# First attention of an audio tower on one Trainium2 core: the mixed values stored by place modulo eight, with 59 tensor_scalar writes for each batch element in place of 11 tensor_tensor writes

## The chip, the cores and the metric

The kernel runs on one core of one Trainium2 chip. The metric is the device time of one execution in microseconds (us). The core has TensorE (PE; its weight loads are a row of their own, PEld), VectorE (DVE), ScalarE (ACT), GpSimd (POOL) and the DMA queues of SyncE (SP). PE computes `stationary.T @ moving`: it first loads the stationary operand from SBUF, then streams the moving one, and writes to PSUM.

## The reference

The network is a convolution with batch norm, then two attentions, the second with a mixture of experts behind it. The change is in the first attention only, which in short is

```
def _L0_attn_ref(x, Wq, Wk, Wv, Wlt):           # x: 16 x 496 x 128, H = 8 heads, e = 64
    q = jnp.einsum('bsd,hde->bhse', x, Wq)
    k = jnp.einsum('bsd,hde->bhse', x, Wk)
    v = jnp.einsum('bsd,hdf->bhsf', x, Wv)
    s_a = jnp.einsum('bhie,bhje->bhij', k, q) / e
    attn = jax.nn.softmax(s_a, axis=-1)
    ax = jnp.einsum('bhtf,bhit->bhfi', v, attn)
    a_x = ax.transpose(0, 2, 1, 3).reshape(b, d, h * s)
    a_flat = a_x.reshape(-1, h * d)
    out = a_flat @ Wlt
    return out.reshape(b, s, d)
```

The two reshapes carry no transposition. For one batch element the mixed values form a 128 x 3968 table (feature f by place h*496 + i), and that table, read flat, is cut into rows of 1024 for the product with `Wlt` (1024 x 128).

## The kernel before

**Stages.** Batch norm and a first layer norm come first. Then the first attention runs over 16 batch elements b and 8 heads h; then the second attention, and the experts at the end. All stages run after each other in the order in which each engine's program is written. Nothing is scheduled by a tool; engines meet by semaphores only.

**One head of the first attention** (`row1`, in the PE program and in the DVE and ACT programs under the same name). With n = 8b + h, PE issues: `maxima(n)`, four products of queries and keys (L474), after a wait for the low parts of the operands (semaphore `x_lo`); `project` of head h+1 (L447 to L449), after a wait for `y_lo`; the first two pieces of `mix` of the head before (L501); `turn_max` (L481); more pieces of `mix`; `scores` (L488, L489); the last piece of `mix`. DVE does for the same n: two row maxima (L1137), `keep_max` (L1118), the `keep_group` calls that are due for the head before, `low_parts(n + 1)` (L1103 writes `xa` and increments `x_lo`, L1104 writes `yb` and increments `y_lo`), and after it the groups that close with the last piece. At h = 6 `split_z1` follows (L1095, L1097), for which PE waits before the projection at h = 7. ACT makes the high parts (L847 to L850) and the exponentials (L855).

**mix and its groups.** The 3968 places of one batch element are cut into 31 segments w of 128 places. Segment w holds places 128w to 128w + 127 on the partitions, and the 128 features and one column for the sum of the weights in the free dimension, so `mix` writes 129 columns. Three segments make a group q in one PSUM bank, w // 3 = q; there are 11 groups, the last with one segment only. Two banks alternate. `keep_group(b, q)` on DVE waits for `seg_made`, takes the reciprocals of the three sums (L1110, into `rden`), multiplies (L1113, into the SBUF tile `mixed`), and increments `seg_kept`. Before it writes the first segment of group q, PE waits until group q-2 is kept.

Heads 0 to 7 close these groups: 0; 1; 2; 3 and 4; 5; 6; 7 and 8; 9 and 10. Each is kept while the next head is worked on. So DVE's keep_group calls stand in row1 at h = 1, 2, 3, 5 and 6 (one group each), at h = 4 and h = 7 (two groups each, both ahead of `low_parts`), and at h = 0 of the next batch element (group 9 ahead of `low_parts`, group 10 of one segment behind it).

**The output projection.** `mixed` is 128 x 3968. Value f of segment w stands at column 31 f + w. That is the flat order in which the reference cuts rows: row s of the product takes columns 8s to 8s + 7, column 8s + c with block c of `wlt`. At h = 0 of the next batch element, behind the last piece of mix, `project_out` (L512) waits until all 11 groups are kept. It then issues 4 x 8 matmuls with a stationary operand of 124 columns of `mixed` at a step of 8 elements (32 bytes), and 128 columns of `wlt` as the moving operand. `values(b, 0)` to `values(b, 7)` (L447 to L449) follow on PE, whose banks are those of the groups; DVE stands at `end1` (L1127), which waits for the product.

An fp32 matmul of this kind shows in the trace as two records on PE and two on PEld. So the 512 matmuls of L512 are 1024 records.

Of the kernel before, what the change touches and what calls it, by code (L numbers as in the profile page):

```python
# [12 lines left out]
ALU = mybir.AluOpType  # L13
# [6 lines left out]
B, T, FIN, D, TAPS = 16, 500, 80, 128, 5  # L20
KIN = 96
S = T - TAPS + 1
NT = 4
R = S // NT
H1, E1 = 8, 64
# [4 lines left out]
SEG = H1 * S // 128  # L30
# [38 lines left out]
def offset(h):  # L69

    return (h * S) % 128


def pieces(h):


    first = h * S // 128
    n = (offset(h) + S + 127) // 128
    return [(first + c, 128 * c, c > 0 or offset(h) == 0, c < n - 1 or (h + 1) * S % 128 == 0)
            for c in range(n)]  # L80


class Steps:
# [22 lines left out]
def tower(nc, xt, conv_w, att1_w, att2_w, rows_w, moe_w, pads, consts, routed, out):  # L106
    with ExitStack() as whole:
        def sem(name):
            return whole.enter_context(nc.semaphore(name))

        def sb(name, shape, dt=F32, ctx=whole):
            return ctx.enter_context(nc.sbuf_tensor(name, shape, dt))
# [47 lines left out]
        a1 = ExitStack()  # L160
# [3 lines left out]
        wlt = sb("wlt", [128, H1, D], ctx=a1)  # L164
# [3 lines left out]

        xa, xb, ya, yb = ([sb(f"{n}{i}", [128, S], F32R, ctx=a1) for i in range(2)] for n in ("xa", "xb", "ya", "yb"))
        val = sb("val", [R, NT, H1, D + 1], ctx=a1)  # L170
        mixed = sb("mixed", [128, D * SEG], ctx=a1)
        raw = mixed[:, 0:A_WLT]
        rden = sb("rden", [128, (SEG + 2) // 3, 3], ctx=a1)
        a1.close()
# [55 lines left out]
        px, py, po = ps[:, 4, :], ps[:, 5, :], [ps[:, 6, :], ps[:, 7, :]]  # L230
# [6 lines left out]
        def tiles(bank, w=D):  # L237
            return bank[0:R, 0:NT * w].rearrange("p (t n) -> p t n", t=NT)
# [18 lines left out]
        pads_zero, seg_made, seg_kept, head_mixed, lt_made, h2_kept, z2_ready, z2_turned, z2_kept = (sem(n) for n in (  # L257
            "pads_zero", "seg_made", "seg_kept", "head_mixed", "lt_made", "h2_kept", "z2_ready", "z2_turned", "z2_kept"))
# [76 lines left out]
        def parts(h):  # L335
            n = len(pieces(h))
            return 2, n - 1, n

        def groups_in(h, a, b):

            return [w // 3 for w, _, _, last in pieces(h)[a:b] if last and (w % 3 == 2 or w == SEG - 1)]
# [52 lines left out]
        def _(pe):  # L394
# [98 lines left out]
            def mix(b, h, first, last):  # L493
                todo = pieces(h)
                for w, col, opens, closes in todo[first:last]:
                    bank, at = po[w // 3 % 2], w % 3 * (D + 1)
                    if opens and w % 3 == 0 and w >= 6:

                        pe.wait_ge(seg_kept, b * NSEG_GROUPS + w // 3 - 1)
                    for t in range(NT):  # L500
                        mm = pe.matmul(bank[:, at:at + D + 1], prob[h % 2][:, t, col:col + 128], val[:, t, h, :],  # L501
                                       start=opens and t == 0, stop=closes and t == NT - 1)
                    if closes and (w % 3 == 2 or w == SEG - 1):
                        mm.then_inc(seg_made, 1)

            def project_out(b):

                pe.wait_ge(seg_kept, (b + 1) * NSEG_GROUPS)
                for t in range(NT):
                    for c in range(H1):  # L510
                        a = H1 * R * t + c
                        mm = pe.matmul(tiles(py)[:, t, :], mixed[:, a:a + H1 * (R - 1) + 1:H1], wlt[:, c, :],  # L512
                                       start=c == 0, stop=c == H1 - 1)
                mm.then_inc(lt_made, 1)

# [6 lines left out]
            def row1(b, first):  # L522


                for h in range(H1):
# [29 lines left out]
                    if h == 0:  # L555
                        if not first:
                            project_out(b - 1)
                        for i in range(8):
                            values(b, i)
# [8 lines left out]
            pe.wait_ge(pads_zero, B * H1)  # L568
            mix(B - 1, H1 - 1, 0, 9)
            project_out(B - 1)  # L570
            pe.wait_ge(x_lo, B * H1 + 1)
            pe.wait_ge(y_lo, B * H1 + 1)
# [410 lines left out]
        def _(dve):  # L983
# [96 lines left out]
            with dve.Fori(0, B // 2) as i:  # L1080
                for k in range(2):
# [4 lines left out]
                    for t in range(NT):  # L1086
                        last = dve.tensor_scalar(z1t[k][:, t, :], resid[:, bass.ds(b, 1), t * D:(t + 1) * D].rearrange("p a n -> p (a n)"),
                                                 ln1_mv[:, bass.ds(b, 1), 2 * t:2 * t + 1].rearrange("p a n -> p (a n)"),
                                                 ln1_rb[:, bass.ds(b, 1), t:t + 1].rearrange("p a n -> p (a n)"),
                                                 ALU.subtract, ALU.mult)  # L1090
# [15 lines left out]
            def keep_group(b, q):  # L1106
                n = min(3, SEG - 3 * q)
                src = po[q % 2][:, 0:n * (D + 1)].rearrange("p (j n) -> p j n", j=n)
                dve.wait_ge(seg_made, b * NSEG_GROUPS + q + 1)
                step.did(dve.reciprocal(rden[:, q, 0:n], src[:, :, D]))  # L1110
                step.wait()
                dst = mixed[:, :].rearrange("p (f w) -> p w f", w=SEG)[:, 3 * q:3 * q + n, :]
                dve.tensor_tensor(dst, src[:, :, 0:D], rden[:, q, 0:n].unsqueeze(2).broadcast_to([128, n, D]),  # L1113
                                  ALU.mult).then_inc(seg_kept, 1)

            def keep_max(rows_, bank, dst, b_h, turned, kept):
                dve.wait_ge(turned, b_h + 1)
# [13 lines left out]
            def row1(b, first):  # L1131
                for h in range(H1):
                    n, mixes = b * H1 + h, h > 0 or not first
                    last_b, last_h = (b, h - 1) if h else (b - 1, H1 - 1)
                    for half in range(2):
                        dve.wait_ge(s_made, 2 * n + half + 1)
                        dve.tensor_reduce(mx1[:, 64 + 2 * half:66 + 2 * half], sc[0:R, 2 * half:2 * half + 2, 0:S],  # L1137
                                          AX.X, ALU.max).then_inc(max_done, 1)
                    keep_max(slice(64, 64 + NT), py, xb[h % 2], n, max_turned, max_kept)
                    if mixes:  # L1140
                        for q in groups_in(last_h, 0, parts(last_h)[1]):
                            keep_group(last_b, q)
                    low_parts(n + 1, (h + 1) % 2)
                    if mixes:
                        for q in groups_in(last_h, *parts(last_h)[1:]):
                            keep_group(last_b, q)
                    if h == H1 - 2:

                        split_z1(b + 1)
                    if h == 0 and not first:  # L1150
                        end1(b - 1)
# [8 lines left out]
            for q in groups_in(H1 - 1, 0, 9):  # L1160
                keep_group(B - 1, q)
# [451 lines left out]
```

## Time and profile before

| | us |
|---|---|
| median of 3 runs | 2526.69 |
| lowest and highest | 2521.1, 2529.13 |
| the profiled execution's own time | 2524.14 |
| its span, first to last instruction | 2522.3 |
| PE busy | 2351.8 (93%) |
| PEld busy | 1900.2 (75%) |
| DVE busy | 1545.8 (61%) |
| ACT busy | 1200.7 (48%) |
| POOL busy | 402.7 (16%) |

The span is what the profile covers; the execution's own time is 1.84 us longer. The page gives a line for each group of instructions with its busy time (the time in which at least one of them is under way) and the mean duration of one. Where durations overlap, count times mean is more than the busy time, and busy time over count is the pace.

### The profile page before, as it was taken

What the parts mean: (1) busy time and instruction counts of PE and PEld (TensorE: products, weight loads), DVE (VectorE), ACT (ScalarE), POOL (GpSimd) and SP (SyncE); (2) the same over time, 40 slices, a digit from 0 to 9 for tenths busy, and PEclk for the clock granted to TensorE, in tenths of its full rate; (3) what the DMA queues carried; (4) which work ended last, traced back from release to release, by engine and by line L of the source; (5) the groups of instructions that cost most, each with busy time, mean ns of one, the idle gap of its engine ahead of it and who ended that gap; (6) DMA issues with size and microseconds to landing.
All of it is one profiled execution on the core that took longest, in us unless ns stands there. A gap on an engine that the chain in (4) does not pass through costs nothing.

```text
span 2522.3 us, 41988 instructions
## 1 busy us (share of the span) xinstructions
PE 2351.8 (93%) x13937; PEld 1900.2 (75%) x13937; DVE 1545.8 (61%) x3081; ACT 1200.7 (48%) x1751; POOL 402.7 (16%) x602
## 2 busy tenths in 40 slices
PE   8689999999999999999999997999999999995797
PEld 3378988899889989988988895666666565663786
DVE  1565665565557555755575556778778678774333
ACT  2454444444445443544454434666566565562343
POOL 1000000000000000000000001133233233233344
PEclk9689999999999999999999998999999999997898
DMA  3000000000000000000000000000000000001774
GB/s 111 0 1 1 1 0 0 0 0 0 0 0 0 0 0 0 0 0 0 0 0 0 0 0 1 1 17 8 8 16 8 8 16 8 8 16 46 240 228 133
DMA packets 25717, 55.31 MB, mean 22 GB/s; under 512 B 10198, under 2 KB 10204, under 8 KB 25552
## 3 DMA queue, kind: packets, MB, share of 16 engines
q1 hardware_dynamic: 13392, 41.42, 5.3%
q0 software_dynamic: 11712, 12.37, 1.9%
q10 hardware_dynamic: 576, 1.06, 0.1%
q8 instruction: 20, 0.33, 0.1%
q14 instruction: 17, 0.14, 0.0%
HBM read 40.10 MB, written 15.68 MB: 22 GB/s over the span
## 4 chain that ended last, share of the span: by engine, by line
PE 70%; DVE 15%; issue 7%; DMA 4%; POOL 3%; ACT 1%; DVEq 1%; POOLq 0%; SPq 0%; ACTq 0%
PE ps L501 22%; PE ps L512 10%; DVE mx L1205 5%; PE ps L488 5%; PE ps L474 5%; PE ps L489 5%; PE ps L447 3%; DMA out<-y,xr 3%; PE ps L409 3%; PE ps L449 3%; PE ps L448 3%; PE ps L629 2%; PE ps L613 2%; PE ps L614 2%; PE ps L481 1%
## 5 line engine op out<-in xcount | busy, mean ns | idle before, releaser
L501 PE MATMUL ps<-val,prob 124*128 124x129 f32 x4864 | 606.0, 275 | 0.2 <-ACT prob L855 0.2
L501 PEld LDWEIGHTS ps<-val,prob 124*128 124x128 f32 x4864 | 591.9, 192 | 18.4 <-ACT prob L855 0.4
L1137 DVE TENSOR_REDUCE mx<-ps 124x2 f32<-124x992 f32 x256 | 292.9, 1186 | 141.8 <-PE ps L474 141.8
L855 ACT ACTIVATE prob<-ps 124x992 f32<-124x992 f32 x256 | 243.4, 998 | 250.2 <-PE ps L489 250.2
L1205 DVE TENSOR_REDUCE mx<-ps 124x2 f32<-124x992 f32 x258 | 294.2, 1180 | 3.7 <-PE ps L598 1.7
L1412 POOL MEMSET prob<- 124x64 f32 (+6 forms) x224 | 70.1, 313 | 1410.8 <-PE ps L481 1394.3
L914 ACT ACTIVATE prob<-ps 124x992 f32<-124x992 f32 x256 | 246.6, 993 | 75.8 <-PE ps L614 73.6
L512 PE MATMUL ps<-wlt,mixed 128*124 128x128 f32 x1024 | 240.7, 397 | 10.9 <-DVE mixed L1113 10.9
L512 PEld LDWEIGHTS ps<-wlt,mixed 128*124 128x124 f32 x1024 | 237.7, 328 | 13.9 <-DVE mixed L1113 13.9
L613 PE MATMUL ps<-qb,kb 128*124 128x496 f32 x512 | 211.1, 412 | 24.8 <-DVE mx L1205 15.7
L488 PE MATMUL ps<-xb,yb 68*124 68x496 f32 x512 | 210.1, 410 | 0.8 <-DVE xb L1118 0.8
L873 ACT COPY val<-ps 124x512 f32<-124x512 f32 x128 | 75.1, 587 | 268.9 <-PE ps L449 261.5
L489 PE MATMUL ps<-xa,ya 128*124 128x496 f32 x512 | 198.4, 387 | 0.0
L614 PE MATMUL ps<-qa,ka 128*124 128x496 f32 x512 | 198.0, 387 | 0.0
L613 PEld LDWEIGHTS ps<-qb,kb 128*124 128x124 f32 x512 | 94.4, 184 | 92.2 <-issue 39.3
L847 ACT CAST xa<-ps 64x496 fp32r<-64x496 f32 x129 | 73.0, 566 | 188.2 <-PE ps L449 188.2
L1127 DVE TENSOR_TENSOR toks<-toks,ps 124x512 f32 (+1 forms) x16 | 11.0, 688 | 243.9 <-PE ps L512 243.9
L1118 DVE TENSOR_TENSOR xb<-ps,cst 4x496 fp32r<-4x496 f32 x128 | 86.0, 672 | 115.7 <-PE ps L481 115.7
L598 PE MATMUL ps<-ka,qa 128*124 128x496 f32 x516 | 151.6, 416 | 2.4 <-DVE kb L1192 2.4
L474 PE MATMUL ps<-ya,xa 128*124 128x496 f32 x512 | 146.8, 409 | 3.2 <-DVE xa L1103 3.2
L1113 DVE TENSOR_TENSOR mixed<-ps,rden 128x384 f32<-128x384 f32 (+1 forms) x176 | 144.7, 822 | 6.1
L1118 DVE TENSOR_TENSOR qb<-ps,cst 4x496 fp32r<-4x496 f32 x128 | 85.8, 670 | 66.2 <-PE ps L603 41.9
(184 smaller groups left out, 3687.6 us busy)
## 6 DMA issues: line engine op xcount, KB each, us to landing
we<-in_moe_w SPq DMA_DIRECT2D x39, 578.0 KB, 4.8
xr<-routed SPq DMA_DIRECT2D x39, 258.0 KB, 4.1
toks<-in_xt SPq DMA_DIRECT2D x4, 750.0 KB, 9.5
routed<-pad SPq DMA_DIRECT2D x5, 258.0 KB, 4.1
out<-y,xr POOLq DMA_INDIRECT x78, 3.7
routed<-pad ACTq DMA_DIRECT2D x4, 258.0 KB, 4.3
mixed<-in_att_w SPq DMA_DIRECT2D x1, 1024.0 KB, 19.2
routed<-pay,place_i POOLq DMA_INDIRECT x64, 4.2
```

The lines of the kernel that those rows point to most:

```text
L474: mm = pe.matmul(sc[0:R, t, 0:S], xa[k][:, t * R:(t + 1) * R], ya[k][:, :], start=True, stop=True)
L488: pe.matmul(sc[0:R, t, 0:S], yb[k][0:E1 + NT, tok], xb[k][0:E1 + NT, :], start=True, stop=False)
L489: mm = pe.matmul(sc[0:R, t, 0:S], ya[k][:, tok], xa[k][:, :], start=False, stop=True)
L501: mm = pe.matmul(bank[:, at:at + D + 1], prob[h % 2][:, t, col:col + 128], val[:, t, h, :], start=opens and t == 0, stop=closes and t == N ...
L512: mm = pe.matmul(tiles(py)[:, t, :], mixed[:, a:a + H1 * (R - 1) + 1:H1], wlt[:, c, :], start=c == 0, stop=c == H1 - 1)
L613: pe.matmul(dst, kb[g][:, tok], qb[j][:, :], start=True, stop=False)
L614: mm = pe.matmul(dst, ka[g][:, tok], qa[j][:, :], start=False, stop=True)
L855: act.activation(prob[h % 2][:, 2 * half:2 * half + 2, offset(h):offset(h) + S], sc[0:R, 2 * half:2 * half + 2, 0:S], ACT.Exp, scale=1.0 / ...
L914: act.activation(prob2[j][:, 2 * half:2 * half + 2, :], pair[PAIR[use + half]][0:R, :, 0:S], ACT.Exp, scale=float(E2) ** -0.5).then_inc(ex ...
L1118: dve.tensor_tensor(dst[rows_, :].rearrange("p (t n) -> p t n", t=NT), bank[rows_, 0:R].unsqueeze(1).broadcast_to([NT, NT, R]), cst[rows_, ...
L1137: dve.tensor_reduce(mx1[:, 64 + 2 * half:66 + 2 * half], sc[0:R, 2 * half:2 * half + 2, 0:S], AX.X, ALU.max).then_inc(max_done, 1)
L1205: dve.tensor_reduce(mx[:, 2 * half:2 * half + 2], pair[PAIR[use + half]][0:R, :, 0:S], AX.X, ALU.max).then_inc(max2_done, 1)
```

## The change

`mixed` gets another order (and 64 columns more). Value f of segment w has the flat place i = 31 f + w, as before. It is now stored at column 496 (7 - c) + i // 8 with c = i % 8, so that the 124 columns that one matmul of the projection loads are adjacent.

For one segment, the eight features f = 8a + r (r = 0 to 7) fall into eight classes c. `by_class(w)` gives for a segment the one or two runs of r for which the columns follow one regular pattern: m = w % 8 + 1 values of r, and the 8 - m others (none if m is 8). Each run is one tensor_scalar on DVE with the segment's reciprocal as its per-partition scalar: it reads m x 16 elements from PSUM, the innermost 16 at a step of 8 elements (32 bytes), and writes them at a step of 31 elements (124 bytes), the m rows 500 elements apart. A group of three segments has 5 or 6 of these; group 10 has two. Together they are 59 instructions for each batch element instead of 11. The written elements are the same in number, 3968 on each partition.

```
+def by_class(w):
+
+    e, m = w // 8, w % 8 + 1
+    low = (0, m, (8 - m) * S + e)
+    return [low] if m == 8 else [low, (m, 8 - m, 4 * m + e - 1)]
...
-        mixed = sb("mixed", [128, D * SEG], ctx=a1)
+        mixed = sb("mixed", [128, D * SEG + 64], ctx=a1)
...
-                        a = H1 * R * t + c
-                        mm = pe.matmul(tiles(py)[:, t, :], mixed[:, a:a + H1 * (R - 1) + 1:H1], wlt[:, c, :],
+                        a = S * (H1 - 1 - c) + R * t
+                        mm = pe.matmul(tiles(py)[:, t, :], mixed[:, a:a + R], wlt[:, c, :],
                                        start=c == 0, stop=c == H1 - 1)
...
-                dst = mixed[:, :].rearrange("p (f w) -> p w f", w=SEG)[:, 3 * q:3 * q + n, :]
-                dve.tensor_tensor(dst, src[:, :, 0:D], rden[:, q, 0:n].unsqueeze(2).broadcast_to([128, n, D]),
-                                  ALU.mult).then_inc(seg_kept, 1)
+                for j in range(n):
+                    for r, m, at in by_class(3 * q + j):
+
+                        dst = mixed[:, at:at + (S + 4) * m].rearrange("p (r x) -> p r x", r=m)[:, :, 0:SEG * 15 + 1:SEG]
+                        last = dve.tensor_scalar(dst, src[:, j, 0:D].rearrange("p (a r) -> p r a", r=H1)[:, r:r + m, :],
+                                                 rden[:, q, j:j + 1], None, ALU.mult)
+                last.then_inc(seg_kept, 1)
```

The order of PE's instructions stays. DVE's queue at h = 4, where two groups are kept between `keep_max` and `low_parts`, reads before (`xb` is the tile of `keep_max`, `xa` and `yb` those of `low_parts`):

```order
L1118 TENSOR_TENSOR xb<-ps,cst 4x496
L1110 RECIPROCAL rden<-ps 128x3
L1113 TENSOR_TENSOR mixed<-ps,rden 128x3x128
L1110 RECIPROCAL rden<-ps 128x3
L1113 TENSOR_TENSOR mixed<-ps,rden 128x3x128
L1103 TENSOR_TENSOR xa<-ps,xa 64x496
L1104 TENSOR_TENSOR yb<-ps,ya 64x496
```

and on the same engine at the same place in the changed kernel, whose line numbers are 7 to 11 higher:

```order
L1117 RECIPROCAL rden<-ps 128x3
L1123 TENSOR_SCALAR mixed<-ps,rden 128x2x16
L1123 TENSOR_SCALAR mixed<-ps,rden 128x6x16
L1123 TENSOR_SCALAR mixed<-ps,rden 128x3x16
L1123 TENSOR_SCALAR mixed<-ps,rden 128x5x16
L1123 TENSOR_SCALAR mixed<-ps,rden 128x4x16 x2
L1117 RECIPROCAL rden<-ps 128x3
L1123 TENSOR_SCALAR mixed<-ps,rden 128x5x16
L1123 TENSOR_SCALAR mixed<-ps,rden 128x3x16
L1123 TENSOR_SCALAR mixed<-ps,rden 128x6x16
...
L1110 TENSOR_TENSOR xa<-ps,xa 64x496
```

Twelve tensor_scalar instructions stand there where two tensor_tensor instructions stood, ahead of the instruction that PE's next `maxima` waits for.

## Rows read from the trace of the kernel before

**Rows 1.** Busy time of each engine in the first attention, 155 to 1521 us.

```profile
core 0: us, PE busy (x) PEld busy (x) DVE busy (x) ACT busy (x) POOL busy (x), PEclk, DMA share, GB/s
155.00:1521.00 1366.00, 1350.20 (x8474) 1225.45 (x8473) 817.10 (x1400) 610.46 (x900) 69.92 (x223) 1.00 0.00 0
```

**Rows 2.** Groups by form, 200 to 1300 us: shapes, count | busy us, mean ns | idle.

```profile
L501 PE MATMUL ps<-val,prob 124*128 124x129 f32 x3889 | 484.9, 275 | 0.0
L501 PEld LDWEIGHTS ps<-val,prob 124*128 124x128 f32 x3888 | 473.4, 192 | 14.5
...
L512 PE MATMUL ps<-wlt,mixed 128*124 128x128 f32 x832 | 195.6, 397 | 8.8 <-DVE mixed L1113 8.8
...
L512 PEld LDWEIGHTS ps<-wlt,mixed 128*124 128x124 f32 x832 | 193.1, 328 | 11.3 <-DVE mixed L1113 11.3
...
L1032 DVE TENSOR_SCALAR ln_out<-toks,ln_mv,ln_r 124x128 f32 x52 | 14.5, 342 | 0.5
...
L1019 DVE BATCH_NORM_STATS2 ln_st<-toks 124x6 f32 x52 | 11.4, 282 | 2.0 <-DVE toks L1127 1.9
```

**Rows 3.** The output projection's records in the whole trace.

```profile
L512 PE MATMUL ps<-wlt,mixed x1024: 340/394/497, 220.5 to 1515.9; 128*124 128x128 f32 x171
```

**Rows 4.** PE's timeline, one batch element: start, length, instructions, idle before.

```profile
676.85 1.16 PE L474 MATMUL ps<-ya,xa 128*124 128x496 f32 x4
...
701.53 1.15 PE L474 MATMUL ps<-ya,xa 128*124 128x496 f32 x4
...
718.70 0.39 PE L447 MATMUL ps<-z_lo,w_hi 128*128 128x496 f32 x1
...
725.78 1.15 PE L474 MATMUL ps<-ya,xa 128*124 128x496 f32 x4
...
734.02 15.04 PE L512 MATMUL ps<-wlt,mixed 128*124 128x128 f32 x64 [0.68 <-DVE mixed L1113]
748.82 0.47 PE L447 MATMUL ps<-w_lo,z_hi 128*124 128x512 f32 x1
```

**Rows 5.** DVE's timeline, the same batch element.

```profile
675.43 0.67 DVE L1103 TENSOR_TENSOR xa<-ps,xa 64x496 fp32r<-64x496 f32 x1
...
698.23 0.85 DVE L1113 TENSOR_TENSOR mixed<-ps,rden 128x384 f32<-128x384 f32 x1
...
700.22 0.67 DVE L1103 TENSOR_TENSOR xa<-ps,xa 64x496 fp32r<-64x496 f32 x1
...
702.25 2.29 DVE L1137 TENSOR_REDUCE mx<-ps 124x2 f32<-124x992 f32 x2 [0.65 <-PE ps L474]
...
717.16 0.68 DVE L1097 TENSOR_TENSOR z_lo<-feat,z_hi 128x496 fp32r<-128x496 f32 x1
...
724.49 0.67 DVE L1103 TENSOR_TENSOR xa<-ps,xa 64x496 fp32r<-64x496 f32 x1
...
733.38 0.17 DVE L1110 RECIPROCAL rden<-ps 128x1 f32<-128x1 f32 x1 [0.32 <-PE ps L501]
733.58 0.38 DVE L1113 TENSOR_TENSOR mixed<-ps,rden 128x128 f32<-128x128 f32 x1
```

**Rows 6.** DVE's groups by form, whole span.

```profile
L1113 DVE TENSOR_TENSOR mixed<-ps,rden 128x384 f32<-128x384 f32 x160 | 138.6, 866 | 5.5
...
L1110 DVE RECIPROCAL rden<-ps 128x3 f32<-128x3 f32 x160 | 28.9, 181 | 20.2 <-PE ps L501 17.6
...
L1385 DVE TENSOR_TENSOR y<-y,xr 128x256 f32<-128x256 f32 x39 | 16.6, 425 | 1.3
...
L1212 DVE RECIPROCAL rden<-ps 124x16 f32<-124x16 f32 x33 | 8.5, 257 | 1.0
...
L1113 DVE TENSOR_TENSOR mixed<-ps,rden 128x128 f32<-128x128 f32 x16 | 6.1, 383 | 0.6
...
L1242 DVE TENSOR_TENSOR lg<-lg,lmax 124x32 f32<-124x32 f32 x17 | 3.3, 192 | 0.6
```

## The prediction, made before the changed kernel was run

> **What bounds the kernel now.** Read the busy times by stage first. In the first attention PE is busy 1350 of 1366 us at a granted clock of 1.00, which is the 2.4 GHz level, and DVE 817 of them [rows 1]. So what PE no longer does there shortens the kernel, as long as no other engine becomes late; and what DVE does more costs nothing until PE waits for it. Next read the groups by form, for the pace of PE's instructions, that is busy time over count. A record of `mix` (L501; 129 moving columns, adjacent stationary columns) takes 484.9/3889 = 0.125 us, and its weight load lasts 192 ns. A record of the output projection (L512; 128 moving columns, stationary at a step of 32 bytes) takes 195.6/832 = 0.235 us, and its load lasts 328 ns, with PEld busy all the time too [rows 2]. The two differ in nothing else that should matter. Then read the timelines, for the gaps between DVE's work and PE's: they say how much later DVE may become.
>
> **What the change gives on PE.** L512 has 1024 records [rows 3]. At the pace of L501 each takes 0.125 instead of 0.235 us: 0.110 x 1024 = 113 us, 7.1 us for each of 16 batch elements. In the timeline, the projection's 64 records of 15.04 us, with `values` directly behind [rows 4], would take about 8 us. During the projection DVE, ACT and POOL stand still, so nothing in its shadow comes to light; `end1` on DVE and `values` on PE both start behind it and move together.
>
> The Trainium skill, "Advanced Engine Details and Errata", section on memory cachelines, gives SBUF lines of 16 bytes and a penalty when each access goes to another line, which a step of 32 bytes does. By that rule, the trace agrees in that the load at this step is the slow one.
>
> **What it costs on DVE.** The trace has no tensor_scalar of this pattern, so it is put together from three terms.
>
> Slope. The tensor_tensor of L1113 takes 866 ns for 384 elements and 383 for 128: 1.89 ns an element. One that writes adjacent elements, also with a broadcast operand, takes (425 - 192)/(256 - 32) = 1.04 [rows 6]. The write at a step of 124 bytes thus costs 0.85 ns an element, and it stays. The read at a step of 32 bytes is new: nothing more at the lower end, another 0.85 at the upper (2.74). I take 1.89, the row with the same write.
>
> Fixed part. Four tensor_scalars in a row (L1032) take 342 ns for one and 4 x 279 for all, so one that follows another adds 258 ns; less 128 x 1.04 that is 125 ns, with two per-partition scalars. A BATCH_NORM_STATS2 (L1019), with none, adds (4 x 219 - 282)/3 = 198, less 133 = 65 ns [rows 2]. With one scalar I take the middle, 95. The first of a row has 342 - 258 = 84 ns more.
>
> A group with six instructions then takes 6 x 95 + 384 x 1.89 + 84 = 1380 ns, 0.51 us more than now; one with five, 0.42 more. Group 10 (two instructions, 128 elements) takes 190 + 242 + 84 = 516, 0.13 more.
>
> Where that lands. A handover from DVE to PE takes 0.06 us: L1113 ends at 733.96, PE starts at 734.02. With it, the room is:
> - h = 4 (groups 3 and 4, twelve instructions): `xa` ends at 700.89, `maxima` starts at 701.53, room 0.58. DVE is 1.02 later, so PE stands 0.44. The row maxima behind it have 0.65 of their own and move with PE.
> - h = 7 (groups 7 and 8, eleven): 725.16 to 725.78, room 0.56, 0.93 later: 0.37.
> - h = 0: group 9's 0.51 more meet 0.32 of idle time before group 10's reciprocal, and group 10 is 0.13 longer: the projection starts 0.32 later.
> - h = 1: 676.10 to 676.85, room 0.69 against 0.51; h = 6: `split_z1` ends at 717.84, its projection starts at 718.70, room 0.80 against 0.51; the other heads have 1.5 or more: nothing [rows 4, 5].
>
> Sum: 1.13 us for each batch element, 18 us in all. These are the covers that hide the rest; if a group became 0.2 us longer than taken here, each batch element would pay about 1.1 more. The wait for a free bank isn't next: group 3 is done at 699.08 [rows 5] and would be at 699.6, and the piece that needs it starts at 700.7.
>
> The Trainium skill, "Vector Engine (DVE) Microarchitecture Reference", section 5.2, has 75 ns as the fixed cost of one instruction in a row, 1.98 ns a column where all streams hop each element, and 2.50 for a destination that steps 24 words. By the first slope a group would take some 1.29 us and the whole 2424 us, by the second 1.49 us and 2442 us (estimates from that page); L1113's 1.89 for a step of 31 words lies between the page's figures for one hopping destination.
>
> **The sum.** 2524.1 (the profiled execution's own time) - 113 + 18 = 2429. The median of the runs is 2.6 above that execution: 2431.
>
> **The rivals.**
>
> *DVE's growth stays hidden.* With 65 ns fixed and 1.89 an element a group takes 1.20 us (0.33 more, 0.27 for five): 0.08 + 0.04 + 0.08 us for each batch element, 3 us in all: 2417. With 1.04 an element the cost is nil: 2414. For it: instructions without a scalar operand do follow each other at 65. Against: L1113 has paid for that write already. 18%.
>
> *The read at a step costs as the write does.* 2.74 an element: a group 570 + 1052 + 84 = 1.71 us, 0.84 more (0.74 for five). h = 4 pays 1.10, h = 7 1.02, h = 0 0.76, h = 1 0.15: 3.0 us each, 48 in all: 2462; with 125 ns fixed 66 in all: 2480. For it: both sides of the instruction step, which none of DVE's long instructions does now. Against: the two penalties may run side by side. 25%.
>
> *DVE becomes the bound, slower than before.* The reciprocals read PSUM at steps of 128 and 516 bytes, and 16 elements take 257 ns, 3 take 181 [rows 6]: 5.8 ns an element. If the step causes that, a group takes 570 + 384 x 5.8 + 84 = 2.88 us, 2.0 more. h = 4 and h = 7 pay 3.4 each, h = 0 2.3, h = 1 1.3, h = 6 1.2, the others 1.1 together: 12.8 us each, 204 in all: 2618. It decides from a group of about 2.2 us on (4.1 ns an element), where the loss for each batch element reaches 7.1 us. Against: a reciprocal may be slow in itself. The Trainium skill, "VectorE: DVE Perf Modes", says that it is an iterative division with a repeat count of 8; by that, the slope isn't the step's. 7%, and 5% for something between 2472 and 2519.
>
> *The change doesn't do what it says:* the projection's pace isn't from the step. PE then gains nothing and pays the 18: 2545. Against: the load itself is 328 against 192 ns. 3%.
>
> **How the numbers follow.** The forecast has 42%, and covers about 2420 to 2445. With the hidden case below and the case of two penalties above, the range is 2410 to 2472; it leaves out the upper part of that second case, the slower ones and little below. A difference of 0.3%, 8 us, is about what a measurement of this kernel tells from no change. Slower by more than that: 7 + 3 and a bit less for overlap, 9%; within it 2%; faster 89%.
>
> **What would show it.** In the profile of the changed kernel: L512's successor at 0.125 us a record, with a load of 192 ns, and 64 of them in 8 us; DVE's busy time in this stage up by about 11 x 0.5 us for each batch element, some 80 us; a group's tensor_scalars in 1.4 us; PE idle of about 0.4 us before `maxima` at h = 4 and 7, released by `xa`, and of 1.0 instead of 0.68 before the projection. It is wrong if PE's load stays over 300 ns, or if idle time stands before `maxima` at h = 1, 2, 3 and 5 too; then the slope is above 3 ns an element.

## The result and the profile after

The changed kernel takes 2406.1 us (median of 4 runs, 2402.1 to 2409.7) against 2524.7 us of the kernel before: a ratio of 0.953, with a 95% interval of 0.951 to 0.955. The direction was as forecast. The gain is 118.6 us where the forecast, 2431 against a median of 2526.7, had 96, and the time lies below the range (2410 to 2472).

The busy times by stage, for the first attention (columns as in [rows 1]), and the groups by form between 200 and 1200 us (columns as in [rows 2]):

```profile
155.00:1400.00 1245.00, 1230.56 (x8457) 1103.73 (x8457) 872.57 (x2147) 612.37 (x904) 69.89 (x223) 1.00 0.00 0
```

```profile
L508 PE MATMUL ps<-val,prob 124*128 124x129 f32 x3864 | 481.6, 275 | 0.0
...
L519 PE MATMUL ps<-wlt,mixed 128*124 128x128 f32 x832 | 94.3, 274 | 11.3 <-DVE mixed L1123 11.3
L519 PEld LDWEIGHTS ps<-wlt,mixed 128*124 128x124 f32 x832 | 91.8, 187 | 13.8 <-DVE mixed L1123 13.8
```

The granted clock is the same. The first record of the projection starts at 224.1 us and the last at 1403.0; before it was 220.5 and 1515.9, so 116.5 us less lie between them [rows 3]. The records of the projection in the whole trace:

```profile
L519 PE MATMUL ps<-wlt,mixed x1024: 272/273/373, 224.1 to 1403.0; 128*124 128x128 f32 x171
```

DVE's busy time in the stage went from 817 to 873 us, PE's share stays near 99%. The projection's weight load lasts 187 ns instead of 328, and its records take 94.3/832 = 0.113 us instead of 0.235 [rows 2].

PE's timeline of one batch element shows both the gain and what is paid for it (start, length, instructions, idle before):

```profile
644.06 1.05 PE L508 MATMUL ps<-val,prob 124*128 124x129 f32 x8
644.87 1.16 PE L481 MATMUL ps<-ya,xa 128*124 128x496 f32 x4
...
654.64 1.95 PE L508 MATMUL ps<-val,prob 124*128 124x129 f32 x16
656.43 0.38 PE L488 MATMUL ps<-cst,mx 124*128 124x124 f32 x2
...
660.26 1.05 PE L508 MATMUL ps<-val,prob 124*128 124x129 f32 x8
661.28 1.16 PE L481 MATMUL ps<-ya,xa 128*124 128x496 f32 x4
...
684.73 1.06 PE L508 MATMUL ps<-val,prob 124*128 124x129 f32 x8
685.67 1.15 PE L481 MATMUL ps<-ya,xa 128*124 128x496 f32 x4
...
692.18 1.05 PE L508 MATMUL ps<-val,prob 124*128 124x129 f32 x8
694.10 7.25 PE L519 MATMUL ps<-wlt,mixed 128*124 128x128 f32 x64 [0.86 <-DVE mixed L1123]
701.11 0.47 PE L454 MATMUL ps<-w_lo,z_hi 128*124 128x512 f32 x1
```

Take starts, not lengths: the records of one group overlap those of the next. The 64 records of the projection go from 694.10 to 701.11, 7.01 us. Before, they went from 734.02 to 748.82, 14.80 us [rows 4]. That is 7.79 us gained for each of 16 batch elements, 124.6 us.

A short stretch of `mix` in front of `maxima` normally takes 0.81 us from start to start (644.06 to 644.87). At h = 4 it takes 1.02 (660.26 to 661.28), at h = 7 0.94: PE stands 0.21 and 0.13 us. Before the projection it stands 0.86 instead of about 0.68 us; from the start of the last piece of mix it takes 1.92 us, 0.19 more than before. The row of before from which that is counted, with the projection at 734.02 [rows 4]:

```profile
732.29 1.05 PE L501 MATMUL ps<-val,prob 124*128 124x129 f32 x8
```

Together 0.53 us, 8.5 us over 16 batch elements. 124.6 - 8.5 = 116, and the two profiled executions differ by 2524.1 - 2408.7 = 115.5. Between the first and the last record of the projection lie 16 of its stretches and 15 of these waits, 124.6 - 8.0 = 116.6, for the 116.5 read above. The same two heads stall in each of the 16 batch elements (in the first, 0.13 and 0.12 us), and at the others the step is 0.81 us throughout.

DVE's timeline at h = 4 shows the two groups ahead of `xa`:

```profile
657.55 0.18 DVE L1117 RECIPROCAL rden<-ps 128x3 f32<-128x3 f32 x1
657.77 1.30 DVE L1123 TENSOR_SCALAR mixed<-ps,rden 128x32 f32<-128x32 f32 x6
658.93 0.17 DVE L1117 RECIPROCAL rden<-ps 128x3 f32<-128x3 f32 x1
659.14 1.25 DVE L1123 TENSOR_SCALAR mixed<-ps,rden 128x80 f32<-128x80 f32 x6
660.42 0.67 DVE L1110 TENSOR_TENSOR xa<-ps,xa 64x496 fp32r<-64x496 f32 x1
661.12 0.68 DVE L1111 TENSOR_TENSOR yb<-ps,ya 64x496 fp32r<-64x496 f32 x1
662.02 2.29 DVE L1148 TENSOR_REDUCE mx<-ps 124x2 f32<-124x992 f32 x2 [0.23 <-PE ps L481]
```

A group with six instructions takes 1.25 to 1.30 us (forecast 1.38), and the second reciprocal starts 0.14 us before the first group's last instruction ends. From the first reciprocal to `xa` it is 2.87 us; before it was 2.21, up to 700.22 [rows 5] from the row

```profile
698.01 0.18 DVE L1110 RECIPROCAL rden<-ps 128x3 f32<-128x3 f32 x1
```

So `xa` is 0.66 us later, not 1.02. PE's `maxima` starts 0.19 us after `xa` ends (661.09 to 661.28); at h = 7 it is 0.13.

### The profile page after: what moved, and what is told of

It reads as the page before. It is cut to its first block, busy times and chain, and to the rows that moved or that the text cites. A ratio compares the mean times of both kernels' runs of the same rounds, so it can differ in the third digit from the quotient of the medians.

```text
span 2406.8 us, 42756 instructions
## 1 busy us (share of the span) xinstructions
PE 2234.9 (93%) x13937; PEld 1782.4 (74%) x13937; DVE 1605.6 (67%) x3849; ACT 1200.4 (50%) x1751; POOL 402.3 (17%) x602
## 4 chain that ended last, share of the span: by engine, by line
PE 67%; DVE 17%; issue 6%; DMA 4%; POOL 3%; ACT 1%; DVEq 1%; POOLq 0%; SPq 0%; ACTq 0%
PE ps L508 22%; DVE mx L1216 6%; PE ps L481 5%; PE ps L519 5%; PE ps L495 4%; PE ps L496 4%; PE ps L454 3%; PE ps L456 3%; PE ps L455 3%; PE ps L416 3%; DMA out<-y,xr 2%; PE ps L636 2%; PE ps L620 2%; PE ps L621 2%; PE ps L488 1%
## 5 line engine op out<-in xcount | busy, mean ns | idle before, releaser
L1123 DVE TENSOR_SCALAR mixed<-ps,rden 128x16 f32<-128x16 f32 (+7 forms) x944 | 209.3, 331 | 6.6
L519 PE MATMUL ps<-wlt,mixed 128*124 128x128 f32 x1024 | 116.0, 274 | 14.2 <-DVE mixed L1123 14.2
L1497 POOL DMA_INDIRECT routed<-pay,place_i x64 | 85.0, 1329 | 256.9 <-DVE pay L1288 200.3
L519 PEld LDWEIGHTS ps<-wlt,mixed 128*124 128x124 f32 x1024 | 112.9, 187 | 17.3 <-DVE mixed L1123 17.3
```

The source lines that it names most:

```text
L519: mm = pe.matmul(tiles(py)[:, t, :], mixed[:, a:a + R], wlt[:, c, :], start=c == 0, stop=c == H1 - 1)
L1123: last = dve.tensor_scalar(dst, src[:, j, 0:D].rearrange("p (a r) -> p r a", r=H1)[:, r:r + m, :], rden[:, q, j:j + 1], None, ALU.mult)
```

## The experiments

The open question is the size of both terms: whether the projection gained more than the 113 us worked out from `mix`, and whether DVE's extra work cost less than 18 us. Two kernels do one half of the change each.

**TensorE's half alone.** On the kernel before, only the load changes; the values that it multiplies are then not those that belong together.

```
-                        a = H1 * R * t + c
-                        mm = pe.matmul(tiles(py)[:, t, :], mixed[:, a:a + H1 * (R - 1) + 1:H1], wlt[:, c, :],
+                        a = S * (H1 - 1 - c) + R * t
+                        mm = pe.matmul(tiles(py)[:, t, :], mixed[:, a:a + R], wlt[:, c, :],
```

> The kernel before, with one edit: the output projection loads adjacent columns, while VectorE still writes in the old order (so the product mixes the wrong values). No cost on VectorE, so this is the gain on TensorE alone. Theory A (what the timelines of both kernels say: a stretch of 64 records goes from 14.80 to 7.01 us, 7.79 us for each of 16 batch elements): 125 us less than before, about 2400. Theory B (the prediction's step: a record goes from 0.235 to 0.125 us): 113 us less, about 2412. The projection's stretch should be 7.0 us by A, 8.0 by B, and the wait before it 0.68 us as in the kernel before.

Measured: 2397.8 us against 2522.5, ratio 0.9514 (0.9501 to 0.9527), 124.7 us less.

```profile
687.41 7.25 PE L512 MATMUL ps<-wlt,mixed 128*124 128x128 f32 x64 [0.68 <-DVE mixed L1113]
694.42 0.48 PE L447 MATMUL ps<-w_lo,z_hi 128*124 128x512 f32 x1
```

The stretch takes 7.01 us, and the wait before it is the 0.68 us of the kernel before. Theory A holds; the 113 us was too small.

**VectorE's half alone.** On the changed kernel, the load at a step of 8 is put back (the same two lines the other way round); again the values multiplied don't belong together.

> The changed kernel, with one edit undone: the projection loads at the step of 8 elements again, while VectorE writes with the 59 tensor_scalars (so the product mixes the wrong values). The cost on VectorE alone. Theory A (idle time of TensorE read from the timelines: 0.21 + 0.13 + 0.19 us for each batch element): 8.5 us more than before, about 2533. Theory B (the prediction's 1.13 us for each batch element): 18 us more, about 2543. If the two edits help or hinder each other, this and the other kernel's gain don't add up to the 118.6 us of the changed kernel.

Measured: 2532.4 us, ratio 1.0036 (1.0024 to 1.0048), 9.8 us more. In its trace the wait before the projection is 0.87 us. Again A (8.5) and not B (18), which the interval (6 to 12 us) excludes. Between the first and the last record of the projection its trace has 8.0 us more than before, 0.53 for each of 15.

**The changed kernel again,** beside these two.

> The changed kernel as it is, on the same chip as the others: 0.953 of the kernel before, about 2406 us.

Measured: 2405.9 us, ratio 0.9536 (0.9523 to 0.9549), 116.6 us less. The halves give 124.7 - 9.8 = 114.9: they add up.

**VectorE's order.** If the stalls of 0.21 and 0.13 us come from the second group that stands ahead of `low_parts`, moving that group behind takes them away. It costs nothing in work.

```
-                        for q in groups_in(last_h, 0, parts(last_h)[1]):
-                            keep_group(last_b, q)
-                    low_parts(n + 1, (h + 1) % 2)
-                    if mixes:
-                        for q in groups_in(last_h, *parts(last_h)[1:]):
-                            keep_group(last_b, q)
+                    due = groups_in(last_h, 0, 9) if mixes else []
+                    for q in due[:1]:
+                        keep_group(last_b, q)
+                    low_parts(n + 1, (h + 1) % 2)
+                    for q in due[1:]:
+                        keep_group(last_b, q)
```

> The changed kernel, with VectorE's order changed at h = 4 and h = 7 only: the second group of the two is kept behind the low parts. By the same reading 0.34 us for each batch element, 5 us less than the changed kernel; the wait before the projection stays at 0.86 us.

Measured: 2400.6 us, ratio 0.9515 (0.9499 to 0.9531) to the kernel before. That is 5.3 us below the 2405.9 of the changed kernel, in another set of runs. PE's timeline at h = 4 and before the projection:

```profile
656.43 1.05 PE L508 MATMUL ps<-val,prob 124*128 124x129 f32 x8
657.24 1.15 PE L481 MATMUL ps<-ya,xa 128*124 128x496 f32 x4
...
680.71 1.05 PE L508 MATMUL ps<-val,prob 124*128 124x129 f32 x8
681.52 1.16 PE L481 MATMUL ps<-ya,xa 128*124 128x496 f32 x4
...
689.96 7.25 PE L519 MATMUL ps<-wlt,mixed 128*124 128x128 f32 x64 [0.87 <-DVE mixed L1123]
```

The step from mix to maxima is 0.81 us at both heads: the stall is gone. The row maxima follow the group with no idle time in between, and the turned maxima come in time, so the stall didn't move elsewhere:

```profile
656.89 1.26 DVE L1123 TENSOR_SCALAR mixed<-ps,rden 128x80 f32<-128x80 f32 x6
658.05 2.28 DVE L1148 TENSOR_REDUCE mx<-ps 124x2 f32<-124x992 f32 x2
661.12 0.67 DVE L1129 TENSOR_TENSOR xb<-ps,cst 4x496 fp32r<-4x496 f32 x1 [0.79 <-PE ps L488]
```

**The same, and at h = 0 both groups ahead of low_parts,** so that group 10 doesn't wait for them (`due[:2]` and `due[2:]` where h is 0).

> The changed kernel, with VectorE's order changed at three heads: at h = 4 and h = 7 the second group of the two is kept behind the low parts of the operands instead of ahead of them, and at h = 0 groups 9 and 10 are both kept ahead of the low parts. If TensorE's 0.21 and 0.13 us before maxima come from the xa that the second group delays, and part of the 0.86 us before the projection from the low parts that stand ahead of group 10, all of the change's cost goes: 0.5 us for each batch element, 8 us less than the changed kernel, about 2398. Rival: the reductions behind are then as late as before, and the stall only moves to the wait for the turned maxima: 2406.

Measured: 2401.6 us (2394.9 to 2402.8), ratio 0.9511 (0.9496 to 0.9525); that is 4.3 us below the changed kernel's 2405.9 (2403.2 to 2408.9) in the same set, in ranges that just don't meet.

```profile
691.92 7.25 PE L519 MATMUL ps<-wlt,mixed 128*124 128x128 f32 x64 [0.78 <-DVE mixed L1123]
```

Only half of what was expected. The wait before the projection falls by 0.09 us, not by the 0.19. DVE now stands 1.35 us for the last segment and then still needs 0.17 us for the reciprocal and 0.49 for two tensor_scalars; that row of work is the wait, whatever stands ahead. Before the change it was 0.38 instead of 0.49 us (L1113 of 128 elements), which is the 0.10 that the wait is still longer than 0.68. The 1.4 us that 0.09 would bring over 16 batch elements don't show in the median, which is 1.0 us above that of the kernel with the first move alone; the intervals of the two overlap nearly whole. Either order beats the changed kernel by a little.

**The read at a step.** One rival held that a tensor_scalar with a step on both sides pays twice. Two kernels take away one step each (the values land in wrong places).

```
-                        last = dve.tensor_scalar(dst, src[:, j, 0:D].rearrange("p (a r) -> p r a", r=H1)[:, r:r + m, :],
+                        last = dve.tensor_scalar(dst, src[:, j, 0:D].rearrange("p (r a) -> p r a", r=H1)[:, r:r + m, :],
```

is the read's edit; the write's is `dst = mixed[:, at:at + 16 * m].rearrange("p (r x) -> p r x", r=m)` with `at = D * (3 * q + j) + 16 * r`.

> The changed kernel, with each tensor_scalar reading m x 16 adjacent elements of PSUM instead of every eighth one; the write is as it was (the values land in wrong places). If the step of the read costs nothing, the durations stay at 233 ns for 16 elements and 443 for 128, 1.88 ns an element. If the read's and the write's penalties only run side by side, they stay too, and the kernel with adjacent writes tells. If the read costs part of the slope, it falls.

> The changed kernel, with each tensor_scalar writing m x 16 adjacent elements of SBUF; the read at a step of 8 elements is as it was (the values land in wrong places). If the write's step makes the slope, it falls from 1.88 to 1.04 ns an element: 128 elements in about 335 ns. If the read at a step costs as much by itself, hidden beside the write so far, the slope stays at 1.88.

The forms with 16 and 128 elements, of the changed kernel, of the one with adjacent reads, and of the one with adjacent writes:

```profile
L1123 DVE TENSOR_SCALAR mixed<-ps,rden 128x16 f32<-128x16 f32 x128 | 29.8, 233 | 1.5
L1123 DVE TENSOR_SCALAR mixed<-ps,rden 128x128 f32<-128x128 f32 x48 | 21.2, 443 | 0.6
```

```profile
L1123 DVE TENSOR_SCALAR mixed<-ps,rden 128x16 f32<-128x16 f32 x128 | 29.9, 233 | 1.5
L1123 DVE TENSOR_SCALAR mixed<-ps,rden 128x128 f32<-128x128 f32 x48 | 21.2, 442 | 0.6
```

```profile
L1124 DVE TENSOR_SCALAR mixed<-ps,rden 128x16 f32<-128x16 f32 x128 | 29.0, 227 | 1.1
L1124 DVE TENSOR_SCALAR mixed<-ps,rden 128x128 f32<-128x128 f32 x48 | 16.6, 345 | 0.6
```

By their durations, the changed kernel has (443 - 233)/112 = 1.88 ns an element, with adjacent reads the same, with adjacent writes (345 - 227)/112 = 1.05, which is the 1.04 of L1385 with no step anywhere [rows 6]. So the step of the read from PSUM lengthens nothing, not even by itself; the whole 0.83 ns is the write's.

But a duration isn't what an instruction costs in a row. These are the first three of group 3, each from a narrow window of the timeline, in the changed kernel and with adjacent writes:

```profile
657.77 0.28 DVE L1123 TENSOR_SCALAR mixed<-ps,rden 128x32 f32<-128x32 f32 x1
657.94 0.38 DVE L1123 TENSOR_SCALAR mixed<-ps,rden 128x96 f32<-128x96 f32 x1
658.16 0.29 DVE L1123 TENSOR_SCALAR mixed<-ps,rden 128x48 f32<-128x48 f32 x1
```

```profile
655.51 0.25 DVE L1124 TENSOR_SCALAR mixed<-ps,rden 128x32 f32<-128x32 f32 x1
655.68 0.31 DVE L1124 TENSOR_SCALAR mixed<-ps,rden 128x96 f32<-128x96 f32 x1
655.90 0.26 DVE L1124 TENSOR_SCALAR mixed<-ps,rden 128x48 f32<-128x48 f32 x1
```

Each starts before the one ahead of it ends. With either write, the second starts 0.17 us behind the first and the third 0.22 behind the second. Over the whole trace the mean step is 139 ns behind 16 elements and 226 behind 96 (145 and 226 with adjacent writes), some 1.1 ns an element and 0.12 us fixed; only behind 128 elements is it longer with the stepped write, 278 for 263. So in a row the write's step is hidden but for the end of the last instruction. DVE at h = 4 with adjacent writes:

```profile
655.29 0.18 DVE L1117 RECIPROCAL rden<-ps 128x3 f32<-128x3 f32 x1
655.51 1.24 DVE L1124 TENSOR_SCALAR mixed<-ps,rden 128x32 f32<-128x32 f32 x6
656.67 0.17 DVE L1117 RECIPROCAL rden<-ps 128x3 f32<-128x3 f32 x1
656.87 1.25 DVE L1124 TENSOR_SCALAR mixed<-ps,rden 128x80 f32<-128x80 f32 x6
658.15 0.67 DVE L1110 TENSOR_TENSOR xa<-ps,xa 64x496 fp32r<-64x496 f32 x1
```

It is 2.86 us from the first reciprocal to `xa`, for 2.87. PE stands 0.20 us at h = 4, 0.02 at h = 7 and 0.16 longer before the projection: 0.38 of the 0.53 us stay. So most of what the change costs on DVE doesn't come from the step of the write; it stays with the number of instructions. The kernels' single times are 2406.9 and 2403.8 us, too close to tell anything.

**From which step the load is slow.** The kernel before, with other steps for the stationary operand; the values multiplied are again others. The edit for a step of 2; for 4, the 2 of the slice and those in `a` are 4.

```
-                        a = H1 * R * t + c
-                        mm = pe.matmul(tiles(py)[:, t, :], mixed[:, a:a + H1 * (R - 1) + 1:H1], wlt[:, c, :],
+                        a = S * (H1 - 2 - c % (H1 - 2 + 1)) + R * t
+                        mm = pe.matmul(tiles(py)[:, t, :], mixed[:, a:a + 2 * (R - 1) + 1:2], wlt[:, c, :],
```

> The kernel before, with the projection's stationary operand at a step of 2 elements (8 bytes) instead of 8 (wrong values). If the load slows down once each element lies in another line of 16 bytes, this one is as fast as adjacent columns: 7.0 us for 64 records, loads of 187 ns. If any step slows it: 14.8 us, loads of 328 ns.

> The kernel before, with the projection's stationary operand at a step of 4 elements (16 bytes), wrong values. Each element then lies in another 16 bytes: if lines of that size matter, 14.8 us for 64 records and loads of 328 ns, as at a step of 8. If the load's price grows with the distance, something between 7.0 and 14.8 us.

The loads at a step of 2 elements, and at a step of 4:

```profile
L512 PEld LDWEIGHTS ps<-wlt,mixed 128*124 128x124 f32 x1024 | 118.1, 192 | 13.9 <-DVE mixed L1113 13.9
```

```profile
L512 PEld LDWEIGHTS ps<-wlt,mixed 128*124 128x124 f32 x1024 | 233.5, 323 | 13.9 <-DVE mixed L1113 13.9
```

| stationary step | load | 64 records, start to start | time of the kernel |
|---|---|---|---|
| 1 (4 bytes) | 187 ns | 7.01 us | 2397.8 us (median of 5) |
| 2 (8 bytes) | 192 ns | 7.33 us | 2401.4 us (one run) |
| 4 (16 bytes) | 323 ns | 14.54 us | 2523.7 us (one run) |
| 8 (32 bytes) | 328 ns | 14.80 us | 2522.5 us (median of 10) |

The edge lies above 8 and at or below 16 bytes; a step of 12 was not tried. A step of 8 bytes costs 0.32 us for 64 records, 5 us in all. The Trainium skill's page "Advanced Engine Details and Errata", section on memory cachelines, has lines of 16 bytes in SBUF and wants at least two hits on each; by that rule, a step of 2 elements is free and one of 4 isn't, and these runs agree but for those 0.32 us. In the trace with a step of 4 the granted clock of the attention is 0.98 instead of 1.00; even so, 3.8 us less than before lie between the first and the last record of its projection, where 16 times 14.80 - 14.54 would be 4.2.

## Why the prediction was wrong

What held: PE bounds the stage; the load's step made the projection slow (187 ns for 328, and the half on PE alone gives all the gain); nothing in the projection's shadow came to light; the write's step shows in a duration as in L1113's (1.88 against 1.89 ns an element), though not in a row; the cost on DVE falls on h = 4, h = 7 and the projection, and not on the other heads; neither the read at a step nor DVE as the bound came true. Two terms of the sum were mis-sized, both to the same side, and under the second lay a wrong picture of a row of instructions.

**The pace of a record, 0.125 us: 0.1095 in the changed kernel.** This is 11.6 of the missing 25 us. The figure was busy time over count of L501. But mix runs in stretches of 8 and 16 records, and the busy time of a stretch ends with the tail of its last record, while the next group has long begun. The timeline has 16 records of 1.95 us, with the next instruction at 1.79 us behind their start: 0.112 us a record, not 0.122. With 8 records the share is larger: 1.05 us for 0.81 in front of `maxima`. For L512 the stretch is 64 long and the tail weighs little (15.04 against 14.80). So the difference of the two paces came out as 0.110 where starts give 7.79/64 = 0.122 us. The timeline of before has the same, one stretch of L501 and what follows it:

```profile
671.20 1.95 PE L501 MATMUL ps<-val,prob 124*128 124x129 f32 x16
672.99 0.38 PE L481 MATMUL ps<-cst,mx 124*128 124x124 f32 x2
```

It was there to be read.

**DVE's cost, 18 us: 9.8 measured alone (8.5 by the timeline).** This is 8 to 9.5 of them. First, the length of a group, 1.38 us for 1.25 to 1.30. The forecast charged every element of the row with the slope of L1113's durations, 1.89 ns, and every further instruction with 95 ns, as if one ended before the next began. The starts show steps of some 0.12 us fixed and 1.1 ns an element: that is L1032's row, 125 ns and 1.04, without the write's step, which counts only in the last instruction. A duration has 233 - 16 x 1.88 = 203 ns fixed. Five steps at L1032's pace and a last instruction of 64 elements come to 5 x 125 + 320 x 1.04 + 203 + 64 x 1.88 = 1281 ns; it is 1.30 us at 657.77 and 1.28 in the mean of all rows of six. In the forecast a fixed part that was too small made up for part of a slope that was too large; that its group came so near is luck. The Trainium skill's "Vector Engine (DVE) Microarchitecture Reference", section 5.2, has some 75 ns fixed for an instruction that follows others; the steps of this row don't agree. DVE's busy time in the stage tells the same, 56 us more where some 80 were forecast. Second, the overlap goes on behind the row: the next reciprocal starts 0.14 us before it ends, where it stood 0.02 us behind the end of L1113 (699.08 to 699.10 in the trace of before). So two groups delay `xa` by 0.66 us, not 1.02. Third, and the other way, the room was too wide: the handover at `maxima` takes 0.19 us at h = 4, not the 0.06 read at the projection, so the room was 0.45 and not 0.58 us. 0.66 - 0.45 = 0.21 is the stall at h = 4; at h = 7 it is 0.13, at the projection 0.19, against 0.44, 0.37 and 0.32 forecast.

With both terms as measured, the same sum gives 2524.1 - 124.6 + 8.5 = 2408.0, and 2410.6 by the offset that the forecast added for the median, for 2406.1 measured. The rest is the offset: it came from a median of three runs, and the median of ten later runs of the kernel before, 2522.5, lies 1.6 us below the profiled execution and not 2.6 above it. From there the sum is 2522.5 - 124.6 + 8.5 = 2406.4.

The range failed for the same reasons. Its lower end was the case with DVE's cost hidden, at the same 113 us. The gain on PE had one value and no bounds, though it was six times the cost. The two terms alone bring the sum to 2410.6, just inside the range; the offset takes the time below it.

## What to carry to other kernels

Take the pace of pipelined instructions from the starts in a timeline, over a stretch and up to the next group's start; busy time over count is too long where stretches are short, and where many stretches are compared with one long one the error lands in the difference. The same holds for a row of VectorE instructions: the slope of their durations isn't what each adds, since the next one starts before the last has ended. Give the largest term of a sum its own bounds.

A layout that makes the stationary operand adjacent, or puts two of its fp32 elements into 16 bytes as a step of 2 does here, can be worth five times as many VectorE instructions when TensorE is the bound and VectorE has room; place those instructions behind the one that TensorE waits for.

## What was not expected of the hardware

- An fp32 weight load of 124 columns takes 187 ns from adjacent elements, 192 at a step of 8 bytes, 323 at 16 and 328 at 32: one edge, with nearly flat sides. The matmuls' pace follows it, 0.110, 0.115, 0.227 and 0.231 us a record.
- VectorE reads fp32 from PSUM at a step of 32 bytes as fast as adjacent elements (442 and 443 ns for 128), while a write to SBUF at a step of 124 bytes takes 1.88 ns an element instead of 1.05 in the duration of one instruction.
- In a row of tensor_scalars of 16 to 96 elements that step costs nothing but at the end: they start 139 to 226 ns apart, with adjacent writes 145 to 226.
- A reciprocal behind a row of tensor_scalars starts 0.13 to 0.17 us before their end (0.08 with adjacent writes), behind a tensor_tensor 0.02 us after it; `xa`, a tensor_tensor, starts 0.03 us after their end. Why it waits for the end and the others don't was not tried.
